# The first chunk's feed-forward part moved into the half steps of the last attention unit

**Profile.** One profiled execution on the slowest core, in us unless ns is written; L12 is line 12 of the kernel. 1 busy time (PEld: TensorE's weight loads), 2 busy tenths in 40 slices (PEclk: granted clock), 3 DMA queues, 4 the chain that ended last, 5 costly groups with the idle time before them and its releaser, 6 DMA issues.

```text
span 912.3 us, 15983 instructions
## 1 busy us (share of the span) xinstructions
PE 710.6 (78%) x5896; PEld 271.2 (30%) x5896; DVE 719.8 (79%) x1031; ACT 521.8 (57%) x1188; POOL 339.9 (37%) x333
## 2 busy tenths in 40 slices
PE   0667888888999899999999889975665686677664
PEld 0443333333323333322233455432111221221212
DVE  7478786988899899899962165847999999999981
ACT  1522455766778777888888635644333553543543
POOL 9200221111111013010010412001988988988981
PEclk9965678999999999999998999987667766776775
DMA  4163122200200000000000000000000000000000
GB/s 115 47 103 60 38 36 72 36 2 2 37 2 2 2 1 3 2 2 2 1 3 2 1 1 26 27 26 27 0 1 0 1 12 1 1 13 0 1 12 13
DMA packets 20884, 16.71 MB, mean 18 GB/s; under 512 B 3983, under 2 KB 19524, under 8 KB 20804
## 3 DMA queue, kind: packets, MB, share of 16 engines
q1 hardware_dynamic: 20804, 15.67, 8.0%
HBM read 11.01 MB, written 4.46 MB: 17 GB/s over the span
## 4 chain that ended last, share of the span: by engine, by line
PE 38%; DVE 35%; issue 9%; ACT 7%; POOL 6%; DMA 2%; SPq 2%; DVEq 0%; ACTq 0%
DVE maxcol L1468 18%; PE bank L767 10%; DVE arena_v L1704 6%; PE bank L749 6%; PE bank L730 4%; PE bank L919 4%; POOL arena_v L549 2%; DVE arena_v L1555 2%; POOL arena_v L568 2%; PE bank L962 2%; PE bank L865 2%; ACT probs L1229 2%; DVE xn L1361 2%; PE bank L736 1%; DMA arena_k<-split_parts 1%
## 5 line engine op out<-in xcount | busy, mean ns | idle before, releaser
L1468 DVE TENSOR_REDUCE maxcol<-bank 128x2 f32<-128x1024 f32 (+3 forms) x320 | 322.9, 1060 | 52.5 <-PE bank L736 29.7
L1229 ACT ACTIVATE probs<-bank 128x512 f32<-128x512 f32 (+3 forms) x640 | 300.2, 536 | 88.5 <-PE bank L749 82.4
L534 POOL TENSOR_SCALAR_AFFINE_SELECT probs<-probs 128x256 f32<-128x256 f32 x128 | 52.3, 408 | 418.2 <-ACT probs L1229 418.0
L767 PE MATMUL bank<-probs,arena_v 128*32 128x256 f32 (+3 forms) x2560 | 190.7, 377 | 0.5 <-POOL probs L534 0.5
L919 PE MATMUL bank<-arena_k,sel 32*128 32x512 f32 x512 | 108.1, 904 | 86.1 <-DVE arena_v L1555 80.8
L1704 DVE TENSOR_TENSOR_SCAN arena_v<-bank,carry,arena_v 128x512 f32<-128x512 f32 x128 | 156.8, 1266 | 6.0 <-POOL arena_v L549 5.2
L1311 ACT ACTIVATE bank<-bank,neg_ag 128x512 f32<-128x512 f32 x128 | 79.3, 658 | 134.1 <-PE bank L919 134.1
L568 POOL TENSOR_TENSOR arena_v<-arena_v,c_rep 128x1024 f32<-128x1024 f32 x63 | 148.2, 2352 | 18.7 <-DVE arena_v L1704 15.1
L749 PE MATMUL bank<-arena_q,arena_k 51*128 51x512 bf16 (+3 forms) x640 | 133.0, 368 | 7.4 <-ACT probs L1229 7.3
L730 PE MATMUL bank<-arena_k,arena_q 48*128 48x512 bf16 (+3 forms) x640 | 124.3, 373 | 17.8 <-DVE maxcol L1468 14.3
L549 POOL TENSOR_SCALAR arena_v<-arena_v 128x1024 f32<-128x1024 f32 x64 | 67.4, 1053 | 76.8 <-DVE arena_v L1555 71.6
(11 more groups left out here) (220 smaller groups left out, 682.5 us busy)
## 6 DMA issues: line engine op xcount, KB each, us to landing
split_parts<-parts SPq DMA_DIRECT2D x8, 384.0 KB, 3.6
arena_q<-split_parts SPq DMA_DIRECT2D x48, 64.0 KB
arena_k<-split_parts SPq DMA_DIRECT2D x48, 64.0 KB
x<-in_L_attn_x SPq DMA_DIRECT2D x4, 256.0 KB, 3.6
arena_q<-maxT SPq DMA_DIRECT2D x64, 3.0 KB
parts<-bc_rows SPq DMA_DIRECT2D x4, 256.0 KB
c_rep<-bc_rows SPq DMA_DIRECT2D x4, 256.0 KB
out_x<-x SPq DMA_DIRECT2D x4, 256.0 KB, 2.3
```

Of the source, the lines that this page charges most:

```text
L767: ins = mm(pv_ps[32 * n:32 * n + 32, lo:hi], vaug[:, j, 4 * quad + n, :], probs[:, s % 3, n, lo:hi], start=(j == 0 and part == 0), stop=(j ...
L1229: f(probs[:, s_ % 3, n, q0:CW], st_bank[(4 * s_ + n) % 3][:, q0:CW], ACT.Exp, scale=DK ** -0.5).then_inc(exp_done, 1)
L1468: v.tensor_reduce(maxcol[:, w_ % 2, i, 2 * m:2 * m + 2, g], job_banks("piece", gp)[:, :, 0:w], AX.X, ALU.max).then_inc(scores_max, 1)
```

**Old kernel.**

- time, median of three runs: 912.21 us (911.13 to 913.3)
- the profiled execution's own time: 914.04 us
- its span: 912.3 us
- TensorE busy: 710.6 us (78%)
- VectorE busy: 719.8 us (79%)
- ScalarE busy: 521.8 us (57%)
- GpSimd busy: 339.9 us (37%)

**Task.**

```python
x = x + _layernorm(_L0_attn_ref(_layernorm(x), WQ, WK, WV, WO))     # 2048 x 128, 16 heads, causal
x = x + _layernorm(_L0_ffn_ref(_layernorm(x), fast_b, w_fc, w_proj, u, v, gate))
x = x + _layernorm(_L1_attn_ref(_layernorm(x), ...))                # Mamba block: 256 inner, 16 states
x = x + _layernorm(_L1_ffn_ref(_layernorm(x), ...))                 # linear, 128 -> 128

def _L0_ffn_ref(x, fast_b, w_fc, w_proj, u, v, gate):
    h = _bitlinear(x, w_fc) + gate * (x @ v.T @ fast_b.T @ u.T)     # 128 -> 512
    r = jnp.maximum(h, 0.0)
    return _bitlinear(r * r, w_proj)                                # 512 -> 128
```

**Change tried.** Chunk 0's up and down products leave the rounds. They are issued in pieces in 16 of the last 20 half steps of the last unit: a transpose first, then eight half-width up products, then, two half steps later, eight quarters of the down product in pairs of two matmuls. VectorE copies the transposed chunk, takes ReLU and squares, where ScalarE and GpSimd did. Its first norm's statistics come behind the last piece on VectorE, its reciprocal deviation on ScalarE behind the last unit's output copy, and its other norms in round 0. The squared values lie in the half of `arena_q` that held the queries of the chunk before. In round 2 the Mamba transpose of chunk 0 stands ahead of the down product of chunk 1 instead of behind it.

```diff
+        FFN0_AT = 2 * (EARLY[1] + 2)
+        FFN0_UP, FFN0_DOWN = FFN0_AT + 1, FFN0_AT + 11
+        relu2_0 = arena_q[:, 0:HT * CW].rearrange("p (m t) -> p m t", m=HT)
+        def pj_bank(c):
+            return bank[3] if c else job_banks("out", UNITS - 1)[:, 1, :]
...
             for k in range(ROUNDS):
-                if in_round(k, 0):
+                if k and in_round(k, 0):
                     for m in range(HT):
                         pool.wait_ge(relu_done, HT * k + m + 1)
...
+            def up_transpose(c, dst):
+                pe.wait_ge(xn_done[1], c + 1)
+                transposed_chunk(1, c, xn, dst)
+
+            def first_chunk(h):
+                if h == FFN0_AT:
+                    pe.wait_ge(maxT_done, UNITS)
+                    pe.wait_ge(attn_done, UNITS - 1)
+                    up_transpose(0, job_banks("out", UNITS - 1)[:, 0, :])
+                if 0 <= h - FFN0_UP < 2 * HT:
+                    m, part = divmod(h - FFN0_UP, 2)
+                    t = slice(CW // 2 * part, CW // 2 * (part + 1))
+                    if part == 0:
+                        pe.wait_ge(xT_done[1], 1)
+                        if m >= 2:
+                            pe.wait_ge(relu_done, m - 1)
+                    ins = mm(job_banks("project", CHUNKS - 1)[:, m % 2, t], fcT[:, P * m:P * (m + 1)], xTc[0][:, t],
+                             start=(part == 0), stop=True, skip_group_check=True)
+                    if part:
+                        ins.then_inc(fc_ps, 1)
+                if 0 <= h - FFN0_DOWN < 2 * TPC:
+                    i, part = divmod(h - FFN0_DOWN, 2)
+                    if i == 0 and part == 0:
+                        pe.wait_ge(relu2_done, HT)
+                    for m in range(2 * part, 2 * part + 2):
+                        ins = mm(pj_bank(0)[:, P * i:P * (i + 1)], relu2_0[:, m, P * i:P * (i + 1)], pjT[:, m, :],
+                                 start=(i == 0 and m == 0), stop=(m == HT - 1), skip_group_check=True)
+                    if i == TPC - 1 and part:
+                        ins.then_inc(pj_ps, 1)
...
                         for v, p in half:
                             scores(v, p)
+                        first_chunk(2 * s_ + m)
                         for part in weigh_at[2 * s_ + m]:
                             weigh(*part)
...
             for k in range(ROUNDS):
-                if k == 0:
-                    up_transpose(0)
-                if in_round(k, 0):
+                if k and in_round(k, 0):
                     up(k)
...
-                if k >= 3 and in_round(k, 2):
+                if in_round(k, 2):
                     mamba_transpose(k - 2)
...
-                if in_round(k, 1):
+                if k > 1 and in_round(k, 1):
                     down(k - 1)
...
-                if k == 2:
-                    mamba_transpose(0)
...
             take_out(UNITS - 1)
+            ln_rstd(3, 0)
             for k in range(ROUNDS):
                 if in_round(k, 0):
-                    if k == 0:
-                        take_xT(1, k, bank[0])
-                    if k == 2:
-                        ln_rstd(3, 0)
-                    for m in range(HT):
+                    for m in range(HT if k else 0):
                         act.wait_ge(fc_ps, HT * k + m + 1)
...
                         f(relu[:, m, :], bank[1 + m % 2], ACT.Relu).then_inc(relu_done, 1)
-                        if k == 2 and m == 1:
-                            ln_rstd(4, 0)
...
                     if k == 0:
                         take_projection(CHUNKS - 1)
+                        ln_rstd(4, 0)
...
+            def first_relu2():
+                dve.wait_ge(xT_ps[1], 1)
+                v.tensor_copy(xTc[0], job_banks("out", UNITS - 1)[:, 0, :]).then_inc(xT_done[1], 1)
+                for m in range(HT):
+                    dve.wait_ge(fc_ps, m + 1)
+                    v.tensor_scalar(relu2_0[:, m, :], job_banks("project", CHUNKS - 1)[:, m % 2, :], 0.0, None,
+                                    ALU.max).then_inc(relu_done, 1)
+                    dve.wait_ge(relu_done, m + 1)
+                    v.tensor_tensor(relu2_0[:, m, :], relu2_0[:, m, :], relu2_0[:, m, :],
+                                    ALU.mult).then_inc(relu2_done, 1)
...
                     if step_base[u] + j == EARLY[1]:
                         for c in range(2):
                             pre_norm(2, 1, c)
+                        first_relu2()
+                        dve.wait_ge(pj_ps, 1)
+                        ln_stats(3, 0, ps_tile(pj_bank(0)))
             take_heads(UNITS - 1)
...
             for k in range(ROUNDS):
                 if k == 0:
                     pre_norm(2, 1, 2)
+                    post_norm(3, 0, ps_tile(pj_bank(0)), x2_done)
+                    pre_stats(4, 0)
                     attention_stats(CHUNKS - 1)
+                    pre_norm(4, 2, 0)
                     attention_norm(CHUNKS - 1)
...
-                if in_round(k, 1):
+                if k > 1 and in_round(k, 1):
                     dve.wait_ge(pj_ps, k)
```

More of the change, by code:

```diff
@@ L832, in _ @@
             turn_out(UNITS - 1)
-            def up_transpose(c):
-                pe.wait_ge(xn_done[1], c + 1)
-                transposed_chunk(1, c, xn, bank[0])
             def up(c):
@@ L848, in down @@
                 pe.wait_ge(relu2_done, HT * (c + 1))
-                if c:
+                if c > 1:
                     pe.wait_ge(x2_done, c)
@@ L991, in _ @@
             for k in range(ROUNDS):
-                if k == 0:
-                    up_transpose(0)
-                if in_round(k, 0):
+                if k and in_round(k, 0):
                     up(k)
                 if in_round(k + 1, 0) and k != 1:
-                    up_transpose(k + 1)
+                    up_transpose(k + 1, bank[0])
                 if k == 0:
@@ L1001, in _ @@
                     pe.wait_ge(sub_done, CHUNKS)
-                    up_transpose(2)
-                if k >= 3 and in_round(k, 2):
+                    up_transpose(2, bank[0])
+                if in_round(k, 2):
                     mamba_transpose(k - 2)
@@ L1240, in _ @@
             take_out(UNITS - 1)
+            ln_rstd(3, 0)
             for k in range(ROUNDS):
                 if in_round(k, 0):
-                    if k == 0:
-                        take_xT(1, k, bank[0])
-                    if k == 2:
-                        ln_rstd(3, 0)
-                    for m in range(HT):
+                    for m in range(HT if k else 0):
                         act.wait_ge(fc_ps, HT * k + m + 1)
-                        if k:
-                            act.wait_ge(relu2_done, HT * (k - 1) + m + 1)
+                        act.wait_ge(relu2_done, HT * (k - 1) + m + 1)
                         f(relu[:, m, :], bank[1 + m % 2], ACT.Relu).then_inc(relu_done, 1)
-                        if k == 2 and m == 1:
-                            ln_rstd(4, 0)
                     if k + 1 < CHUNKS:
@@ L1614, in _ @@
                     bound_input(k - 3)
-                if in_round(k, 1):
+                if k > 1 and in_round(k, 1):
                     dve.wait_ge(pj_ps, k)
-                    ln_stats(3, k - 1, ps_tile(bank[3]))
-                    post_norm(3, k - 1, ps_tile(bank[3]), x2_done)
+                    ln_stats(3, k - 1, ps_tile(pj_bank(k - 1)))
+                    post_norm(3, k - 1, ps_tile(pj_bank(k - 1)), x2_done)
                     pre_stats(4, k - 1)
```

**After the run.** Change in run time: +0.59%.

The changed kernel takes 919.27 us (median of 20 runs), the kernel before 913.3 us (median of 20 in the same comparison). The ratio is 1.0059, 95% interval 1.0040 to 1.0078: slower by 5.4 us, the interval 3.7 to 7.1 us. The profiled execution of the changed kernel has a span of 918.8 us, that of the kernel before 912.3 us.

What follows compares the result with a forecast made beforehand. TensorE was taken to bound attention's last unit, ending 8.0 us later; behind it chunk 2's ReLU came about 0.9 us later and 0.9 us was gained after, a sum near zero: 911.9 us, range 908.9 to 914.4 us.

Steps and rivals of the forecast that it cites:

- VectorE is free, matrix work costs its full length: Attention's last unit: elementwise work costs nothing in VectorE's 21.00 us of idleness; matrix work with a transpose costs about 7.5 us.
- TensorE sets the pace: Attention's last unit: a half step is TensorE's 0.57 us of weighing and 0.41 us of scores, end to end, 0.98 us.
- Half a microsecond for sixteen interruptions, attention 8.0 us longer: Attention's last unit: about 7.5 us of moved work plus 0.5 us for sixteen interruptions, so attention ends 8.0 us later.
- way to the slower side: Last unit's half steps: each interruption costs some 0.15 us in reloading weights and waiting, 2.4 us in all, giving 914.3 us.
- The rounds give back 7.5 us less 0.4, then 0.9 us: Behind attention: 7.5 us back, 0.4 us for the new norm, chunk 2's ReLU 0.9 us later; then 0.9 us gained.
- the place where the down product ran beside the norm chain: Rounds: chunk 0's down product ran beside the last chunk's norm chain, so removing it only lengthens TensorE's wait of 2.71 us.
- The clock: Rounds: the two up products behind the wait for chunk 2's ReLU stay slow, 3.12 us.
- a way to faster: Rounds: the wait ahead of chunk 2's ReLU shrinks and TensorE keeps its clock over it, giving 909.5 us.

**Why the prediction was wrong.**

The forecast was 911.9 us, no change to speak of, within 908.9 to 914.4 us. The kernel became slower by 5.4 us (ratio 1.0059; the medians are 919.27 and 913.3 us), outside that range.

**Main cause.** Two parts. First, with the moved work in it TensorE sets the pace of attention's last unit, and the work cost 9.6 us there (20.44 to 30.05 us with the clock full) for 7.5 us of nominal work, while the rounds behind gave back 8.0 us (80.08 to 72.07 us; 78.40 to 70.81 us, so 7.6 us, in a pair at full clock): 1.6 to 2.0 us lost. Second, and larger, TensorE ran at half clock in more places. In the profiled pair that is 1.5 us at the first pieces and 3.1 us at the end of the rounds, where the first spreadings for the scan took 5.80 us instead of 3.09; another 0.9 us fell in the scan, for no cause that the traces show. With TensorE's waits at the end of the rounds filled with useless matmuls in both kernels, that stretch took 40.82 us in both, and the changed kernel lay 1.7 us above the other by medians (0.9 us by means, give or take 3.0) instead of 5.4.

- **VectorE is free, matrix work costs its full length.** Right, but for a short wait. ReLU, square and copy went into 21 us of idleness: with chunk 0's products left out and this work kept, the last unit was 0.59 us longer, the length of its four transposes. That "TensorE sets the pace" is not exact: in a plain half step of 0.98 us TensorE has 0.89 us to do, and ScalarE's two exponentials fill all of it. So each piece got 0.09 us back.
- **Half a microsecond for sixteen interruptions, attention 8.0 us longer.** The first step that failed, a mis-sized term. A piece with 0.43 us of columns (a product over 512 columns at full clock takes 0.86 us elsewhere in the trace, and a piece is half of one) took 0.63 us; less the 0.09 us, that is 0.54 us for an up piece, and the sixteen came to 9.0 us, with 0.59 us for the transposes 9.6 us. The nominal work is 16 times 0.43 and the transposes, 7.5 us, as forecast, so the interruptions cost 2.1 us in place of 0.5. With each matmul cut to 8 columns the sixteen pieces alone still lengthened the unit by 5.7 us. In the trace the pieces use the whole array between matmuls on 51 rows and matmuls into 32 rows of the output. The Trainium skill's page "TensorEngine Tiling (Array Packing)", section "Key Properties", says that changing the tiling mode drains TensorE; the 0.2 us beside the columns of each piece agree with it, but no run here separates a drain from a weight load that is not hidden. The prediction's way to the slower side had nearly this size, 0.15 us for each, but added its 2.4 us on top of the 0.5 us that it replaces; by its own terms it gives 913.8 and not 914.3 us. This step alone would have left the time inside the range.
- **The rounds give back 7.5 us less 0.4, then 0.9 us.** Right in its two sums. Chunk 2's ReLU went from 10.49 us late at attention's end to 3.42 us late, 7.07 us back, and by the third chunk's product 2.48 us were left, 0.94 us more. With chunk 0's products taken out of the whole kernel the rounds gave back the same 8.0 us, so the loss of the place where the down product ran beside the norm chain did not show. That its norm no longer stands ahead of chunk 2's ReLU may have made up for it; no run separates the two.
- **The clock.** The step that put the time outside the range, and the larger miss: a term that the prediction held at nothing. It carried the half clock behind one wait over as it stood (3.12 us for two up products, then 3.59 us), took a change of clock only for a way to faster, and held the rest of the kernel for a constant. It isn't: the last stretch of the rounds took 45.2 us before and 48.3 us after with the same instructions. Nor was the 3.12 us a property of that wait: the kernel before has the same instructions up to there with and without filler, and took 1.98 us for them the other time. The waits at the end of the rounds (2.09, 3.76 and 0.91 us before) each precede work at half clock in one trace or another, and with them filled all of it ran at full clock. The Trainium skill's page "TensorE: Matmul & The Clock Gate", section "What's actually happening", has the clock gated by how busy the engine was of late, and says that where it changes varies from run to run; the traces agree, with those 3.12 and 1.98 us for the same products behind the same wait.
- **What stays open.** Whether the change makes the late half clock more frequent or the profiled executions happened to have it. The three traces with pieces in attention and no filler have 47.4 to 48.3 us there, the three without pieces 45.2 to 45.9 us, one execution each. In favour of a link, the kernel before with its rounds shifted by 2.7 us and nothing else became slower by 6.3 us (3.3 to 9.7), more than the shift; against it, the profiled execution of that kernel took 45.9 us there and not 48. The half clock at the first pieces showed in one of three traces with whole pieces, so its 1.5 us is not a loss of every execution. And 5.4 us is a mean over runs whose first 490 us may differ by more than that with the same instructions.

**What to carry to other kernels.**

Work moved into a stage that TensorE bounds is paid there in full, plus an entry fee for each piece: read the fee from a half step with and without one, look which engine has no gap in the plain one, and set both against what the old place gives back. When two kernels run the same instructions at different lengths, compare them stage by stage at points with the same instruction, and look at the granted clock first. Here half clock behind waits of 0.91 to 3.76 us on TensorE cost 4.3 us in one kernel's trace and 7.4 us in the other's; before restructuring around such waits, fill them and see what the stage is worth at full clock.

**What the runs showed of the hardware.**

With 27 filler matmuls in three waits (about 6 us on TensorE, an estimate from 12 of them taking 2.68 us), a stretch of 45.2 us took 40.8 us in the trace; from the input product to the spreadings the granted clock was 1.00, where it had been down to 0.72 and 0.62 over two products. The mean of all runs fell by less, 1.5 us, with an interval from -1.6 to 4.7 us. The same two products behind the same wait of 2.71 us took 3.12 us in one execution and 1.98 us in another (granted clock 0.62 and 1.00), with the same instructions ahead of them. A delay of 2.68 us at one point made a kernel of 912 us slower by 6.3 us. A matmul piece with 0.43 us of columns took 0.63 us between matmuls of other shapes, and one with 0.86 us took 1.05 us. And the first 490 us, the same instructions in every kernel, took 484.1 us in one execution and 489.1 to 490.8 us in the seven others.
